# Expert sums by two chains of accumulating DMAs, and 26 second products in three half-precision passes

## The diff under test

`W2` is split on GpSimd in turn 0 into an f16 high and a bf16 low part. For the experts named in `SPLIT` the second product is the sum of W_hi h_hi, W_lo h_hi and W_hi h_lo, where h_hi is the upper half of each f32 of `h32`, read in place, and h_lo is their difference, which VectorE writes (`POOL_UNITS` is empty). The weighing of experts 0 and 1 writes straight into one of two `acc` pairs; the experts 2, 4, 6 and 3, 5, 7 are added by DMAs that accumulate, issued from GpSimd, one chain for each parity, and GpSimd adds the two sums once a group. The last group is still added by GpSimd (from slot 4) and VectorE. In the turns from 1 on bw of group g+3 is added in slot 5 of turn g, in place of slot 7 of the turn before. The low halves of expert 7 are taken ahead of the weighing in slot 0. In turn 0 VectorE's `gate_weights(1)` stands before `scale_v(3)`.

```diff
+SPLIT = {1: (3, 7), 2: (0, 3, 7), 3: (0, 3, 7), 4: (0, 3, 7), 5: (0, 3, 6, 7), 6: (0, 1, 3, 6, 7), 7: (0, 1, 2, 3, 4, 5)}
+POOL_UNITS = {}
+LOW_BUFS = 4
...
-        acc = sb("acc", [P, HALF])
+        acc = [[sb(f"acc{i}{k}", [P, HALF]) for k in range(2)] for i in range(2)]
...
+        def wait_dma(eng, g, e):
+            eng.wait_ge(S[by_dma[e % 2]], 16 * (3 * g + e // 2))
+
+        def add_by_dma(pool, g, e):
+            pool.wait_ge(S["wy_ready"], EXPERTS * g + e + 1)
+            if e > 3 or g > 0:
+                wait_dma(pool, g, e - 2)
+            pool.dma_start(acc[g % 2][e % 2][:, :], wy[e % WBUFS][:, :], accum_op=ALU.add).then_inc(
+                S[by_dma[e % 2]], 16)
+
+        def merge_sums(pool, g):
+            wait_dma(pool, g, EXPERTS - 2)
+            wait_dma(pool, g, EXPERTS - 1)
+            pool.tensor_tensor(acc[g % 2][0][:, :], acc[g % 2][0][:, :], acc[g % 2][1][:, :],
+                               ALU.add).then_inc(S["sums_merged"], 1)
...
+        def low_of_h(eng, g, c, done):
+            e = c // HALVES
+            eng.wait_ge(S["h_ready"], UNITS * g + c + 1)
+            eng.wait_ge(S["mm2_done"], EXPERTS * g + e - LOW_BUFS // HALVES + 1)
+            eng.tensor_tensor(h_lo[c % LOW_BUFS][:, :], h32[c % BUFS][:, :], h_hi[c % BUFS],
+                              ALU.subtract).then_inc(S[done], 1)
...
 # GpSimd, turn(g)
                 for p in range(EXPERTS):
-                    if p >= 5:
-                        add_expert(pool, g, p - 4)
-                    if p < 4 and g > 0:
-                        add_expert(pool, g - 1, p + 4)
+                    if p == 7 and g == 0:
+                        split_w2()
                     if p == 0 and has(a):
                         finish_mix(a)
...
+                    if p < 3 and g > 0:
+                        add_by_dma(pool, g - 1, p + 5)
+                    if p == 4 and g > 0:
+                        merge_sums(pool, g - 1)
...
+                    if p >= 5 and g < GROUPS - 1:
+                        add_by_dma(pool, g, p - 3)
+                    if p >= 4 and g == GROUPS - 1:
+                        add_expert(pool, g, p - 3)
+                    if p == 5 and g > 0 and has(c):
+                        add_bw(c)
                     if p == 7 and has(d):
                         low_half(d)
-                        add_bw(d)
...
 # TensorE, second_product(g, e), where is_split(g, e)
+                for c in range(HALVES * e, last + 1):
+                    for w in (w2_hi, w2_lo):
+                        for k in range(2):
+                            pe.matmul(y_p[e % 2][k * C:(k + 1) * C, :], w[:, c, :],
+                                      h_hi[c % BUFS][:, k * HALF:(k + 1) * HALF],
+                                      start=(c == HALVES * e and w is w2_hi), stop=False, skip_group_check=True)
+                if lows_until(g, last, False) > 0:
+                    pe.wait_ge(S["low_by_dve"], lows_until(g, last, False))
...
+                for c in range(HALVES * e, last + 1):
                     for k in range(2):
+                        ins = pe.matmul(y_p[e % 2][k * C:(k + 1) * C, :], w2_hi[:, c, :],
+                                        h_lo[c % LOW_BUFS][:, k * HALF:(k + 1) * HALF],
+                                        start=False, stop=(c == last), skip_group_check=True)
...
 # VectorE
+                direct = e < (2 if g < GROUPS - 1 else 1)
+                to = acc[g % 2][e] if direct else wy[e % WBUFS]
...
                     if p == 7:
                         top_two(1)
+                        gate_weights(1)
                         scale_v(3)
-                        gate_weights(1)
...
+                    if p == 0:
+                        lows(g - 1, EXPERTS - 1)
                     if p >= 3:
                         weigh(g, p - 3)
-                    elif g > 0:
+                    else:
                         weigh(g - 1, p + 5)
+                    if p > 0:
+                        lows(g, p - 1)
```

More of the change, by code:

```diff
@@ L40, with is_split, on_pool, lows_until @@
 HALF = GT // 2
+SPLIT = {1: (3, 7), 2: (0, 3, 7), 3: (0, 3, 7), 4: (0, 3, 7), 5: (0, 3, 6, 7), 6: (0, 1, 3, 6, 7), 7: (0, 1, 2, 3, 4, 5)}
+POOL_UNITS = {}
+LOW_BUFS = 4
+def is_split(g, e):
+    return e in SPLIT.get(g, ())
+def on_pool(g, c):
+    return c in POOL_UNITS.get(g, ())
+def lows_until(g, c, pool):
+    return sum(1 for i in range(g + 1) for n in range(UNITS if i < g else c + 1)
+               if is_split(i, n // HALVES) and on_pool(i, n) == pool)
 def build(nc, x, W_in, dt_bias, A_log, D_param, ln_gamma, ln_beta, W_out, Wg, bg, W1, b1, W2, b2, out):
@@ L78, in build @@
         w1_lo = sb("w1_lo", [P, EXPERTS * HIDDEN], F16)
+        w2_hi = sb("w2_hi", [P, UNITS, C], F16)
+        w2_lo = sb("w2_lo", [P, UNITS, C], BF16)
         wg_hi = sb("wg_hi", [P, 2 * EXPERTS], F16)
@@ L158, in build @@
         h32 = [sb(f"h32_{i}", [P, GT]) for i in range(BUFS)]
+        h_lo = [sb(f"h_lo{i}", [P, GT], BF16) for i in range(LOW_BUFS)]
         gb = [sb(f"gb{i}", [P, HALF]) for i in range(EXPERTS)]
         wy = [sb(f"wy{i}", [P, HALF]) for i in range(WBUFS)]
-        acc = sb("acc", [P, HALF])
+        acc = [[sb(f"acc{i}{k}", [P, HALF]) for k in range(2)] for i in range(2)]
         out_s = sb("out_s", [P, TILES, C])
@@ L183, in build @@
             idx_ready gap_ready tanh_ready gates_ready hot_ready hw_ready wd_ready
-            wdt_psum wdt_sbuf gates_stored z_psum h_ready mm2_done wy_ready acc_added
-            flipped out_ready out_done""".split()
+            wdt_psum wdt_sbuf gates_stored z_psum h_ready mm2_done wy_ready acc_added even_by_dma odd_by_dma sums_merged
+            flipped out_ready out_done w2_high w2_split low_by_dve low_by_pool""".split()
         S = {n: sem(n) for n in names}
@@ L253, in build @@
         v_hi = [upper(t[:, :]) for t in v]
+        h_hi = [upper(t[:, :]) for t in h32]
         rg_hi = upper(rg[:, :])
@@ L271, in copied @@
             return IMAGES * (g - 1) + b
-        def added(g, e):
-            return (EXPERTS - 1) * g + e
+        by_dma = ("even_by_dma", "odd_by_dma")
+        def wait_dma(eng, g, e):
[11 more added lines that the diff above has]
+                               ALU.add).then_inc(S["sums_merged"], 1)
         def add_expert(eng, g, e):
             eng.wait_ge(S["wy_ready"], EXPERTS * g + e + 1)
[L280 to L287, removed]
+            if e > 1:
+                eng.wait_ge(S["acc_added"], e - 1)
+            eng.tensor_tensor(acc[g % 2][0][:, :], acc[g % 2][0][:, :], wy[e % WBUFS][:, :],
+                              ALU.add).then_inc(S["acc_added"], 1)
+        def low_of_h(eng, g, c, done):
[4 more added lines that the diff above has]
+                              ALU.subtract).then_inc(S[done], 1)
         N_CONV, N_FFN = 16 * 7, 16 * 4
@@ L437, in fill, with split_w2, lows @@
                 scales_in(3)
+            def split_w2():
+                pool.wait_ge(ffn_loaded, N_FFN)
+                pool.tensor_copy(w2_hi[:, :, :], w2_s[:, :, :]).then_inc(S["w2_high"], 1)
+                pool.wait_ge(S["w2_high"], 1)
+                pool.tensor_tensor(w2_lo[:, :, :], w2_s[:, :, :], w2_hi[:, :, :],
+                                   ALU.subtract).then_inc(S["w2_split"], 1)
+            def lows(g, e):
+                for c in range(HALVES * e, HALVES * (e + 1)):
+                    if is_split(g, e) and on_pool(g, c):
+                        low_of_h(pool, g, c, "low_by_pool")
             def turn(g):
-                a, d = g + 1, g + 4
+                a, c, d = g + 1, g + 3, g + 4
                 for p in range(EXPERTS):
-                    if p >= 5:
-                        add_expert(pool, g, p - 4)
-                    if p < 4 and g > 0:
-                        add_expert(pool, g - 1, p + 4)
+                    if p > 0:
+                        lows(g, p - 1)
+                    elif g > 0:
+                        lows(g - 1, EXPERTS - 1)
+                    if p == 7 and g == 0:
+                        split_w2()
                     if p == 0 and has(a):
@@ L455, in turn @@
                         scales_in(d)
+                    if p >= 5 and g < GROUPS - 1:
[4 more added lines that the diff above has]
+                        add_bw(c)
                     if p == 7 and has(d):
                         low_half(d)
-                        add_bw(d)
                 if g == GROUPS - 1:
-                    for e in range(4, EXPERTS - LATE):
+                    for e in range(5, EXPERTS - LATE):
                         add_expert(pool, g, e)
@@ L890, in second_product @@
                     pe.wait_ge(S["o_copied"], copied(FILL_Y, 0))
-                for c in range(HALVES * e, HALVES * (e + 1)):
+                if not is_split(g, e):
+                    for c in range(HALVES * e, HALVES * (e + 1)):
+                        for k in range(2):
```

(55 more changed lines are left out.)

## The computation

```python
x = x + conv(ln_c(x))            # gated state mixing per image, width 64 -> 128 -> 64
t = tokens(x)                    # 8192 tokens of 64
xf = ln_t(t)
top_w, top_i = top_k(xf @ Wg + bg, 2); w_dense = one_hot(top_i) * softmax(top_w)
out = 0
for e in range(8):
    h = gelu(xf @ W1[e] + b1[e])                  # 64 -> 256, all tokens, all experts
    out = out + w_dense[:, e] * (h @ W2[e] + b2[e])   # 256 -> 64
x = t + out
```

## Baseline

| | before |
|---|---|
| median of 3 | 315.44 us (315.16 to 315.48) |
| profiled execution | 314.11 us, span 312.3 us |
| TensorE busy | 288.9 us (92%) |
| VectorE busy | 224.9 us (72%) |
| ScalarE busy | 213.5 us (68%) |
| GpSimd busy | 151.4 us (48%) |
| GpSimd `acc` additions, L287 | 54, 75.3 us busy |
| TensorE second products, L893 | 504 instructions, 123.3 us busy |
| TensorE first products, L879 | 768 instructions, 125.5 us busy |

### Profiler output for the unedited kernel

The page is one execution under the profiler, slowest core; times in us unless marked ns, Lnnn a source line. Parts: engine busy times, 40 slices in busy tenths (PEclk is TensorE's granted clock), DMA queues, the critical chain, the costliest instruction groups (busy, mean ns, idle before and its releaser), DMA issues.

```text
span 312.3 us, 6681 instructions
## 1 busy us (share of the span) xinstructions
PE 288.9 (92%) x2307; PEld 127.9 (41%) x2307; DVE 224.9 (72%) x720; ACT 213.5 (68%) x418; POOL 151.4 (48%) x125
## 2 busy tenths in 40 slices
PE   2987978999799999999999999999999999999995
PEld 2876843543243344343444334343434323323232
DVE  4997894799558896989699896787767465922135
ACT  1454597697479776977788777976667676556650
POOL 5242425737650498409970798137802681433061
PEclk9999799999799999999999999999999999999999
DMA  3990001820173127101630146012720173127111
GB/s 86 212 189 8 3 0 34 192 52 0 29 176 73 36 61 181 35 2 49 164 98 3 38 118 128 28 35 48 164 65 16 42 172 79 35 60 181 37 34 34
DMA packets 48065, 23.38 MB, mean 75 GB/s; under 512 B 6928, under 2 KB 47520, under 8 KB 48032
## 3 DMA queue, kind: packets, MB, share of 16 engines
q1 hardware_dynamic: 47152, 22.92, 30.9%
q10 hardware_dynamic: 880, 0.05, 0.2%
HBM read 20.59 MB, written 2.36 MB: 73 GB/s over the span
## 4 chain that ended last, share of the span: by engine, by line
PE 58%; DVE 8%; ACT 7%; issue 6%; POOL 2%; DVEq 0%; ACTq 0%; POOLq 0%
PE bank L893 28%; PE bank L879 20%; ACT h L609 4%; PE bank L848 2%; ACT L539 2%; PE bank L782 2%; DVE hw L1357 1%; DVE wd L1360 1%; PE bank L808 1%; PE bank L864 1%; PE bank L908 1%; PE bank L816 1%; ACT L543 1%; PE bank L929 1%; POOL rstd L408 1%
## 5 line engine op out<-in xcount | busy, mean ns | idle before, releaser
L609 ACT ACTIVATE h<-bank,b_c 128x1024 f32<-128x1024 f32 x128 | 136.2, 1113 | 40.3 <-PE bank L879 39.5
L893 PE MATMUL bank<-h,w_s 128*64 128x512 f32 x504 | 123.3, 611 | 0.0
L1370 DVE SCALAR_TENSOR_TENSOR wy<-bank,b_c,gb 128x512 f32<-128x512 f32 x63 | 46.8, 746 | 48.3 <-PE bank L893 48.2
L879 PE MATMUL bank<-xt,w_hi 64*128 64x512 f16 x512 | 76.9, 379 | 1.0 <-ACT h L609 0.7
L287 POOL TENSOR_TENSOR acc<-acc,wy 128x512 f32<-128x512 f32 x46 | 65.2, 1417 | 14.6 <-DVE wy L1370 12.0
L893 PEld LDWEIGHTS bank<-h,w_s 128*64 128x64 f32 x504 | 30.9, 137 | 52.4 <-issue 50.3
L287 POOL TENSOR_TENSOR acc<-wy 128x512 f32<-128x512 f32 x8 | 10.1, 1268 | 84.5 <-PE bank L929 83.0
L879 PE MATMUL bank<-xt,w_lo 64*128 64x512 f16 x256 | 48.6, 376 | 0.0
L879 PEld LDWEIGHTS bank<-xt,w_hi 64*128 64x128 f16 x512 | 19.4, 94 | 42.2 <-ACT h L609 18.7
L1097 DVE BATCH_NORM_STATS2 st<-x 128x6 f32<-128x64 f32 x128 | 17.7, 212 | 16.9 <-POOL x L424 13.2
L387 POOL TENSOR_TENSOR rstd<-veps,neg_half 128x8 f32<-128x8 f32 x8 | 14.2, 1773 | 23.1 <-DVE veps L1111 22.0
(11 more groups left out here) (138 smaller groups left out, 420.2 us busy)
## 6 DMA issues: line engine op xcount, KB each, us to landing
gb<-gates_dram SPq DMA_DIRECT2D x128, 128.0 KB, 4.8
out_dram<-out_s SPq DMA_DIRECT2D x7, 256.0 KB, 2.3
w<-in_L_ffn_W_dram SPq DMA_DIRECT2D x2, 512.0 KB, 6.0
x<-in_x_dram SPq DMA_DIRECT2D x2, 256.0 KB, 3.1
x<-in_x_dram SPq DMA_DIRECT2D x1, 512.0 KB, 3.9
w_s<-in_L_ffn_W_dram SPq DMA_DIRECT2D x1, 512.0 KB, 7.8
gates_dram<-wdt SPq DMA_DIRECT2D x8, 32.0 KB, 1.8
out_dram<-out_s SPq DMA_DIRECT2D x2, 128.0 KB, 1.8
```

What stands on the lines that cost most here:

```text
L609: act.activation(h32[c % BUFS][:, :], z_p[c % 2][:, :], ACT.Gelu, bias=b1_c[:, c:c + 1], scale=1.0 / WSCALE).then_inc(S["h_ready"], 1)
L879: ins = pe.matmul(z_p[c % 2][:, k * HALF:(k + 1) * HALF], w[rows, c * P:(c + 1) * P], xt[g % 2][rows, part * HALF:(part + 1) * HALF], star ...
L893: ins = pe.matmul(y_p[e % 2][k * C:(k + 1) * C, :], w2_s[:, c, :], h32[c % BUFS][:, k * HALF:(k + 1) * HALF], start=(c == HALVES * e), sto ...
L1370: dve.scalar_tensor_tensor(out=wy[e % WBUFS][:, :], in0=y_p[e % 2], scalar=b2_c[:, e:e + 1], in1=gb[e][:, :], op0=ALU.add, op1=ALU.mult).t ...
```

## Timing with the edit

The kernel now needs 2.7% less time.

The changed kernel took 306.72 us, median of four (306.47 to 306.85), beside 315.3 us for the kernel before (314.31 to 315.48): a ratio of 0.9733, 95% interval 0.9711 to 0.9755, or 8.6 us less. The profiled execution took 306.85 us with a span of 305.0 us, 7.3 us under the 312.3 us of before. The times of the kernel before fall into two groups: eleven of its 18 runs took 314.0 to 314.5 us and seven 315.1 to 315.7 us. Three of the four runs behind the 315.3 us are of the upper group; against the lower one the gain would be some 7.6 us.

The account below looks back on a forecast made before the run. TensorE was taken to bound the kernel. Gains of 3 us over groups 1 to 4 and 6 us in groups 5 to 7 gave 315.4 - 9 = about 306.5, taken as 307 us, range 301.5 to 314.

Parts of the forecast that it names:

- Moving bw and the low halves only orders work.: Moving bw and the low halves of pair 7 was taken only to order work; no gain was counted for it.
- 0.47 us a pair, 12.2 us in all.: TensorE's 26 shortened pairs: 1.40 us in place of 1.87 each, 12.2 us in all if nothing else becomes the limit.
- 3 us over groups 1 to 4.: Middle turns: VectorE near 33.5 us against 32.5 for TensorE, so little gain, put at 3 us over these groups.
- There I count most of 15 times 0.47, 6 us.: Groups 5 to 7, where VectorE is less busy: most of the saving of 15 pairs at 0.47 us, 6 us.
- The accumulating DMAs should stay off the path.: Expert sums by DMA: two slots, some 8 us, for each chain link, engines busy 0.27 to 0.34; no delay expected.
- It fits only because seven GpSimd additions a turn leave.: VectorE's middle turns: three pairs add 8.2 us to some 29; additions leaving GpSimd give back 3 to 4 us.
- The strongest case against the forecast: Subtractions cost 1.86 us, VectorE needs about 36 us each middle turn; about 319 us; slower by over 0.2%: chance 0.09.

Follow-up runs that it names:

- the unsplit kernel: The changed kernel with no pair split: all second products f32, no low halves taken, DMA chains, order of bw and gates kept; 308.12 us (0.9808).

## Afterwards

### Why the prediction held, and where its steps did not

The change made the kernel 8.6 us faster (315.3 to 306.7 us), and 307 us had been forecast. That the sum came out is luck: it put the whole gain of 9 us on the three-pass pairs, which brought about 2 us, and left out two gains that brought about 6 us.

**The main cause.** Most of the gain needs no three-pass pair: with all pairs left in f32 the changed kernel took 308.1 us, 6.3 us less than the 314.4 us of the kernel before beside it. Two things make it. First, the gates of group 1 are formed before `scale_v(3)` in turn 0. That one line, moved alone in the kernel before, gave 311.05 us, 3.4 us less: it takes away a TensorE wait of 2.00 us, and the spell of low granted clock (0.59 and 0.56 in two stretches of 2 us) behind it, in which a pair took 3.45 us in place of 1.94. Second, the additions leave GpSimd. VectorE's same work falls by 4.9 us in a 35 us stretch (30.26 to 25.38), and TensorE's late waits for the gates (0.66, 0.66 and 1.10 us) vanish: 2.6 us over turns 5 to 7, where a turn runs from one flip of the expert sums to the next. The move of bw and the direct weighing of two experts lie in this difference as well and were not tried apart. In these waits two short VectorE instructions took 1.29 and 1.23 us beside additions of GpSimd, and 0.23 us where there was none. The three-pass pairs add the last 1.4 to 2.4 us.

**"Moving bw and the low halves only orders work."** This took the small reorderings to be worth nothing. The step failed by omission: the forecast named neither the gates nor the fall of the clock. The wait of 2.00 us and the digit 7 at 78 to 86 us in the clock row of the kernel before were both there to read. The shares of the parts depend on the order in which they are taken, as they overlap: with the additions gone from GpSimd and only the gates put back, the wait was 1.48 us, the clock stayed up, and the kernel took 307.7 us, 0.95 us more than the change.

**"0.47 us a pair, 12.2 us in all."** The forecast took a second product to hold TensorE's chain of work for 1.87 us in f32 and for 1.40 us in three passes, the time of the twelve matmuls of a first product. This term was too large: the twelve of a three-pass pair hold the chain for 1.45 us (one record of the last four is missing here):

```profile
292.54 1.02 PE bank L972 x8
293.56 0.43 PE bank L981 x3
```

The slots agree. Here are TensorE's second products in two adjoining late slots, first of the unsplit kernel (3.27 us from start to start), then the third passes of the changed one (2.85 us):

```profile
247.88 1.94 PE L961 MATMUL bank<-h,w_s 128*64 128x512 f32 x8
...
251.15 1.94 PE L961 MATMUL bank<-h,w_s 128*64 128x512 f32 x8
```

```profile
276.64 0.60 PE L981 MATMUL bank<-h_lo,w_hi 128*64 128x512 bf16 x4
...
279.49 0.60 PE L981 MATMUL bank<-h_lo,w_hi 128*64 128x512 bf16 x4
```

The slots are 0.42 us apart. Turns 6 and 7 without subtractions give 0.41 us a pair, 10.7 us for 26. The subtractions on VectorE take 7.0 us of it back: with `h_lo` left at zero and no subtraction the kernel took 301.6 us, and 195.5 us in place of 202.4 from the first flip of sums on. Waits of TensorE for ScalarE's Gelus take another 0.5 us in each of turns 2 to 4. What is left is some 2.3 us, as the profiles of the changed kernel and of the one with no pair split have it.

**"3 us over groups 1 to 4."** The forecast had VectorE near 33.5 us a turn against 32.5 for TensorE, and still a small gain. That VectorE becomes the limit is right, and its load was not underrated: taking the additions off GpSimd gave it back 4.9 us in 35, where 3 to 4 us a turn were forecast. But the gain has the wrong sign: turns 2 to 4 last 34.00, 34.41 and 34.30 us against 33.85, so they lose 1.2 us. Taking the nine pairs of groups 2 to 4 out of the split left the time the same, 306.5 us. With the pairs split VectorE is busy 33.58 of 35 us there, and TensorE waits in turn 3 for 0.40 us on the gates `wd`, 0.83 us on `us`, an input of the mixing that GpSimd finishes, and 0.67 us on Gelus, where the kernel with no pair split has 0.18 us in all. The longest of them:

```profile
146.18 0.62 PE L802 MATMUL bank<-ident,us 128*128 128x128 f16 x8 [0.83 <-POOL us L434]
```

**"There I count most of 15 times 0.47, 6 us."** Turns 5 to 7 and the tail did shorten by 5.7 us, but 2.6 us of that is the additions off GpSimd. The pairs themselves, 16 in these stretches, gave 1.24, 0.38, 0.58 and 0.85 us, 3.1 us. Only turn 5 and the tail gave the full 0.41 us a pair.

**"The accumulating DMAs should stay off the path."** What they carry arrives in time in every turn but the last. (Their issue is not quite free: in the middle turns GpSimd's `us`, for which TensorE waits 0.83 us, stands behind a DMA issue that itself waits 3.25 us for a `wy` of VectorE.) The chain of waits of the changed kernel in turn 7, before the last flip of sums:

```profile
265.87 4.25 DMA acc<-wy
...
270.16 4.78 issue
...
274.95 6.32 DMA acc<-wy
...
281.81 6.53 DMA acc<-wy
...
288.47 1.96 POOL acc L312
...
290.48 0.66 PE bank L1016 x4
```

The second link starts 4.8 us after the first has landed, because VectorE takes the low halves of expert 7 (from 271.64 us) ahead of the weighing (273.92 us) that this DMA adds. Then two DMAs of 6.3 and 6.5 us and the merge on GpSimd follow, and TensorE waits 1.80 us. The forecast gave each link two slots of 4 us; the slots at 271 to 277 us last 2.86 us, so two of them are 5.7 us, less than these links. In this turn the low halves' new place is not free either. That it is the order which costs is read from the trace; putting it back was not tried. Without the subtractions the links took as long (6.3 us from issue to issue), but the gap was gone, and TensorE was busy in all of those 27 us.

**"It fits only because seven GpSimd additions a turn leave."** The 52 subtractions fit on VectorE only with the additions on DMAs. This held, and more strongly than forecast. With the three-pass pairs kept and the additions back on GpSimd the kernel took 328.3 us, 21.5 us over the change: VectorE was busy 34.04 of 35 us, a subtraction took 1.50 us in place of 1.37, and turns 2 to 4 lasted 37.1 to 37.5 us. The strongest case against the forecast, in which VectorE needs about 36 us a turn and the kernel takes 319 us, is in kind what the change would have met without its DMAs. The mechanism shows in one instruction whose size never changes, a multiplication of 128x64 on VectorE: 0.226 us in the mean with the additions on DMAs, 0.626 us before, 0.961 us with additions and subtractions together. The Trainium skill, "SBUF — State Buffer", section "Who interferes with whom", says that a VectorE instruction with two SBUF inputs contends with a GpSimd instruction that reads SBUF, and calls the ports that the two share an exclusive lock. The traces agree: the multiplication takes either some 0.23 us or 1.17 to 1.30 us, and in the kernel before the long one starts 0.06 us behind a GpSimd addition and ends with it, about 1.3 us later. With additions and subtractions together most of its eight executions are long.

### What to carry to other kernels

When a change bundles several parts, price each of them against the waits that the trace shows, the one-line reorderings too: a wait of 2 us that ends in a lower clock costs nearly twice its length. Before work is moved onto a helper engine to unload the limiting one, add it to that engine's load in each stage by itself. In turns 2 to 4 that sum, an estimate from 25.38 us in 35 and six subtractions of 1.37 us, is 32.8 us a turn. The turn was to shrink to 32.6 us, and the saving on TensorE was lost. And taking two-input work off GpSimd can be worth more for what VectorE gets back (4.9 us in 35) than for GpSimd's own time.

### What the runs showed of the hardware

- Two TensorE waits at the same point of the program, 2.00 and 1.48 us long, were followed by a granted clock of 0.59 in one execution and 1.00 in the other. The length of the wait alone does not decide: waits of 2.06 and 2.19 us ahead of the flip of the gates of group 0, in the changed kernel and in the one with the gates put back, were followed by 1.00.
- The first stretch differs between executions with nothing changed in it on TensorE or VectorE: the first flip of gates starts at 48.03 us before and at 49.25 us after, and at 48.18 to 50.63 us in the other variants of the changed kernel. Before, the clock stood at 0.64 and 0.50 in 32 to 36 us, over filler matmuls; after, at 0.77, 0.50 and 0.87 in 36 to 42 us, over products that others wait for. A difference of 1 to 2 us between two profiles of this kernel can come from there alone.
- An accumulating DMA of 256 KB from SBUF to SBUF landed 4.9 us after its issue by the median, 3.3 to 8.3 us in all, and held GpSimd for 0.94 us. The Trainium skill, "DMA: Bandwidth & Descriptors", section "Anatomy of one DMA — SWDGE (gpsimd) path", has a fit of 2.0 us plus the bytes over 436e3 a microsecond for DMAs issued by GpSimd; the estimate from it is 2.6 us. The measured DMAs accumulate, and some run beside the loads of the gates; no run separates what each of these adds, and the measurement decides.
